# Reordering the span transfers and the first root of a mixture step

## What was changed

On SP's queue the masks' load, with its wait for the second half of the mask products, moves from ahead of the spans' store and reload to behind them. On GpSimd the root of pair n + 2's variance moves from between the second and the third pair of gathers to ahead of the first. On DVE the variance moves from behind the expert logits to ahead of the second block of queries, and the shift that uses the root from between the two halves of the mask products to ahead of the first.

```diff
--- before.py
+++ after.py
@@ -621,11 +621,6 @@
                     else:
                         sp.wait_ge(oh_turned, at(sp, n + 2))
                     sp.dma_start(onehot_dram[:].rearrange("(r q) -> r q", q=PAIR), onehotT[32:48, :]).then_inc(oh_out, 16)
-                    if now:
-                        wait_all(sp, (oh_out, n * 16 + 32), (cme_ready, n * 2 + 2))
-                    else:
-                        sp.wait_ge(oh_out, at(sp, n * 16 + 32))
-                    sp.dma_start(masks[:].rearrange("p c e q -> p (c e q)"), onehot_dram[:].partition_broadcast(128)).then_inc(masks_in, 16)
                     for c in range(TOP):
                         if now:
                             wait_all(sp, (rel_ready, n * 2 + c + 3), (bias_in[c], n * 64 + 64))
@@ -638,6 +633,11 @@
                         else:
                             sp.wait_ge(span_out[c], at(sp, n * 16 + 32))
                         skew(c)
+                    if now:
+                        wait_all(sp, (oh_out, n * 16 + 32), (cme_ready, n * 2 + 2))
+                    else:
+                        sp.wait_ge(oh_out, at(sp, n * 16 + 32))
+                    sp.dma_start(masks[:].rearrange("p c e q -> p (c e q)"), onehot_dram[:].partition_broadcast(128)).then_inc(masks_in, 16)
 
             load_tokens(0, ha[:, 0], ha_in[0])
             load_tokens(1, ha[:, 1], ha_in[1])
@@ -734,24 +734,23 @@
                 ahead2, ahead, now, late = stages(k)
                 if k is None or 0 <= k - 2 < pairs:
                     scatter(n - 2, par)
+                if ahead2:
+                    pool.wait_ge(veA_ready, at(pool, n + 3))
+                    if k is None or k >= -1:
+                        pool.wait_ge(src_ready, at(pool, n + 2))
+                    pool.sem_inc(pool_turn, 1)
+                    nc.gpsimd.tensor_tensor(rsA[:].rearrange("p a b -> p (a b)"), veA[:].rearrange("p a b -> p (a b)"), neghalf[0:TT, 0:6], ALU.pow).then_inc(rsA_ready, 1)
                 if ahead:
                     pool.wait_ge(qidx_ready, at(pool, n + 2))
                     if now:
                         pool.wait_ge(qt_done, at(pool, n * 2 + 2))
-                for s in range(3):
-                    if ahead:
+                    for s in range(3):
                         for j in ((0, 1), (), (2,))[s]:
                             pool.wait_ge(q_out[j], at(pool, n * 16 + 32))
                         pool.sem_inc(pool_turn, 1)
                         for c in range(TOP):
                             pool.indirect_dma_start(qg[:, c, s, :].bitcast(U32), None, query_dram[:, :],
                                                     bass.IndirectOffsetOnAxis(ap=qidx[:, 3 * c + s:3 * c + s + 1], axis=0)).then_inc(q_got[c], 16)
-                    if s == 1 and ahead2:
-                        pool.wait_ge(veA_ready, at(pool, n + 3))
-                        if k is None or k >= -1:
-                            pool.wait_ge(src_ready, at(pool, n + 2))
-                        pool.sem_inc(pool_turn, 1)
-                        nc.gpsimd.tensor_tensor(rsA[:].rearrange("p a b -> p (a b)"), veA[:].rearrange("p a b -> p (a b)"), neghalf[0:TT, 0:6], ALU.pow).then_inc(rsA_ready, 1)
                 if now:
                     pool.wait_ge(veB_ready, at(pool, n + 1))
                     nc.gpsimd.tensor_tensor(rsB[:, :], veB[:, :], neghalf[0:TT, 0:3], ALU.pow).then_inc(rsB_ready, 1)
@@ -1488,6 +1487,9 @@
                 if ahead:
                     take_queries(n, 0, k)
                     two_experts(n)
+                if ahead2:
+                    source_variance(n + 2, par)
+                if ahead:
                     take_queries(n, 1, k)
                     two_gates(n, par, k)
                 if now:
@@ -1496,17 +1498,15 @@
                     take_queries(n, 2, k)
                 if late:
                     expert_logits(n - 1)
-                if ahead2:
-                    source_variance(n + 2, par)
                 if late:
                     choose(n - 1)
+                if ahead2:
+                    source_shift(n + 2, k)
                 if now:
                     masked(n, 0, k)
                 if ahead:
                     clipped(n + 1, 0)
                     clipped(n + 1, 1)
-                if ahead2:
-                    source_shift(n + 2, k)
                 if now:
                     masked(n, 1, k)
                 if ahead:
```

## The program it belongs to

```python
gates = _topk_gates(x @ gate_w, KA)
q = (jnp.einsum('bsd,edh->bseh', x, q_w) + q_b) * HD ** (-0.5)
k = x @ k_w + k_b
v = x @ v_w + v_b
scores = jnp.einsum('bqeh,bkh->beqk', q, k)
rel_s = jnp.einsum('bqeh,rh->beqr', q, rel_table)
rel_idx = jnp.clip(pos[None, :] - pos[:, None], -MAXP, MAXP) + MAXP
scores = scores + jnp.take_along_axis(rel_s, rel_idx[None, None], axis=-1)
p = jax.nn.softmax(scores, axis=-1)
ctx = jnp.einsum('beqk,bkh->bqeh', p, v)
out = jnp.einsum('bqeh,ehd,bqe->bqd', ctx, o_w, gates)
```

## The kernel as it stood

| | |
|---|---|
| median of 3 runs | 3878.36 us (3872.01 to 3883.67) |
| the profiled execution | 3882.82 us, span 3881.0 us |
| TensorE (PE) busy | 3037.3 us, 78% |
| VectorE (DVE) busy | 2445.3 us, 63% |
| GpSimd (POOL) busy | 962.8 us, 25% |
| chain that ended last | DMA 18%, PE 13%, POOL 8%, DVE 8% |
| of it, store of the spans | 6% |
| of it, reload of the spans | 4% |
| the masks' load | x32, 1320.0 KB each, 6.7 us to landing |
| the spans' store | x64, 493.5 KB each, 9.1 us to landing |

### Its profile

How to read it: one execution, slowest core, us unless ns; L and a number is a source line. 1 busy time by engine, 2 the same in 40 slices (tenths; PEclk the granted TensorE clock), 3 DMA queues, 4 the chain that set the end, 5 groups by cost and what they waited for, 6 DMA issues and landing times.

```text
span 3881.0 us, 61178 instructions
## 1 busy us (share of the span) xinstructions
PE 3037.3 (78%) x20957; PEld 2046.7 (53%) x20957; DVE 2445.3 (63%) x6063; ACT 1606.8 (41%) x5581; POOL 962.8 (25%) x1063
## 2 busy tenths in 40 slices
PE   3589999999999999778888888888888886488200
PEld 2445555555555555456556566656666665366100
DVE  3557777777777777646666666666666665666433
ACT  2256556665566665523233233332332332377100
POOL 0100000000000000022333333322333332466677
PEclk9878888888888888888888998998989988799655
DMA  6100010000000000133434444444444442365565
GB/s 172 44 15 22 22 31 24 22 22 22 27 28 22 23 22 23 29 107 113 117 118 130 130 130 130 128 128 124 126 128 116 126 124 84 113 183 183 164 165 163
DMA packets 241954, 349.18 MB, mean 90 GB/s; under 512 B 40155, under 2 KB 202519, under 8 KB 237423
## 3 DMA queue, kind: packets, MB, share of 16 engines
q1 hardware_dynamic: 199151, 263.87, 23.0%
q0 software_dynamic: 39360, 79.55, 7.3%
q10 hardware_dynamic: 3136, 1.84, 0.2%
HBM read 189.13 MB, written 155.96 MB: 89 GB/s over the span
## 4 chain that ended last, share of the span: by engine, by line
DMA 18%; PE 13%; POOL 8%; DVE 8%; issue 7%; SPq 2%; ACT 1%; DVEq 0%; POOLq 0%
DMA rel_span<-arena 6%; POOL arena L785 4%; DMA arena<-rel_span 4%; DMA expert_queries<-arena 3%; PE bank_p L1864 3%; DMA arena<-routed_rows,rowi 2%; PE bank_c L1864 2%; DMA arena<-expert_queries,qidx 2%; PE wide L1857 2%; POOL arena L747 2%; PE wide L1893 2%; DVE arena L1318 1%; SPq L597 1%; POOL rsA L754 1%; DVE arena L1419 1%
## 5 line engine op out<-in xcount | busy, mean ns | idle before, releaser
L861 ACT ACTIVATE arena<-arena 128x165 f32<-128x165 f32 x1536 | 645.7, 424 | 185.5 <-DVE arena L1224 185.3
L1218 DVE TENSOR_TENSOR arena<-wide,decay 128x990 f32<-128x990 f32 x256 | 302.5, 1182 | 227.4 <-PE wide L1711 225.8
L703 POOL COPY arena<-arena 128x192 f32<-128x192 f32 x128 | 40.9, 350 | 1321.6 <-DVE arena L1240 1321.6
L1857 PE MATMUL wide<-ow,arena 128*110 128x256 f32 x1536 | 356.3, 394 | 3.3 <-DVEq L1423 3.3
L1857 PEld LDWEIGHTS wide<-ow,arena 128*110 128x110 f32 x1536 | 277.1, 182 | 82.1 <-issue 12.4
L747 POOL DMA_INDIRECT arena<-expert_queries,qidx x192 | 203.5, 1060 | 402.2 <-DMA expert_queries<-arena 340.5
L1224 DVE TENSOR_REDUCE arena<-arena 128x6 f32<-128x990 f32 x256 | 300.0, 1172 | 0.1
L861 ACT ACTIVATION_READ_ACCUMULATOR arena<-arena 128x1 f32 x1536 | 291.1, 190 | 0.0
L1864 PE MATMUL bank_p<-qw,arena 128*110 128x512 f32 x384 | 226.4, 721 | 81.5 <-DVE arena L1318 81.5
L1711 PE MATMUL wide<-arena 32*128 32x165 f32 (+1 forms) x4096 | 230.4, 388 | 0.0
L757 POOL TENSOR_TENSOR rsB<-veB,neghalf 110x3 f32<-110x3 f32 x32 | 49.2, 1536 | 679.6 <-DVE veB L1472 679.6
(11 more groups left out here) (270 smaller groups left out, 6581.0 us busy)
## 6 DMA issues: line engine op xcount, KB each, us to landing
expert_queries<-arena SPq DMA_DIRECT2D x96, 440.0 KB
masks<-onehot_rows SPq DMA_DIRECT2D x32, 1320.0 KB, 6.7
rel_span<-arena SPq DMA_DIRECT2D x64, 493.5 KB, 9.1
expert_rows<-arena SPq DMA_DIRECT2D x180, 128.0 KB
arena<-h_rows SPq DMA_DIRECT2D x64, 330.0 KB
h_rows<-arena SPq DMA_DIRECT2D x32, 330.0 KB
arena<-rel_span SPq DMA_DIRECT2D x128, 82.5 KB
resid_rows<-resid SPq DMA_DIRECT2D x32, 330.0 KB
```

Source lines behind the costliest of these rows:

```text
L861: last = nc.scalar.activation(row, row, ACT.Exp, bias=lmax[:, place, 3 * (j % 2) + s:3 * (j % 2) + s + 1], scale=1.0, accum_out=sums[:, s, ...
L1218: nc.vector.tensor_tensor(lsc[:, place].rearrange("p s (h k) -> p h s k", h=2), both, same, ALU.mult).then_inc(ls_taken, 1)
L1857: i = mm(ACC[j // 2][0:TT, (j % 2) * D:(j % 2 + 1) * D], lhs(j), rhs, start=seq_start and j != 1, stop=last_, skip_group_check=True)
```

## Measured

Change in run time: -4.6%.

The changed kernel takes 3700.67 us (median of 4, 3686.22 to 3705.29) beside 3876.6 us for the kernel before in the same rounds: a ratio of 0.9538, 95% interval 0.9508 to 0.9569, about 176 us less. The profiled execution took 3686.22 us, its span is 3684.4 us.

A forecast was written before the change was run, and what follows sets the result against it. TensorE, nearly full otherwise, was taken to bound the step; 2.6 + 1.4 = 4.0 us a step, times 32 steps, is 128 us: 3878 - 128 = 3750 us, 8 times in 10 between 3690 and 3815.

The forecast's parts named there:

- The wait of the score addition moves from the DMA to TensorE: DVE's score addition in a mixture step: the bias lands by about 2195, before TensorE's scores; query additions come about 4 us earlier.
- The size of it, 2.6 us a step: TensorE's idle time for the query additions, 57.1 us in about 22 steps, counted as a gain of 2.6 us a step.
- The root leaves the chain, 1.4 us a step: GpSimd's root, 1.37 us between the gathers, leaves the chain; counted as a gain of 1.4 us a step.
- a possible loss: Moved variance, 1.00 us in its first part alone, stands ahead of DVE's second query block and can delay the gathers.
- The mis-sized term: the clock: TensorE will run less often at the lower clock after a wait; more gain possible, no size given, not in the sum.
- The strongest way to a slower kernel: Late masks' load shares DMA engines with reloads, bias no earlier; variance adds 1.0 us a step: about 3910 us; slower 0.05.

## Review

### Why the prediction was right, and which term was mis-sized

**The main cause.** The change takes away two waits of TensorE in every mixture step, nearly independent of each other, and with them much of the time that TensorE ran at its lower clock. One wait stood before the matmuls that make the next pair's queries, and came from the bias, which landed late; the other was for the queries that GpSimd gathers. Over 31 steps a step went from 50.1 to 43.9 us: the wait before the query matmuls fell by 2.2 us (2.6 to 0.4), the wait for the gathered queries by 1.1 us (2.6 to 1.5), smaller waits by 0.2 us, and the busy time for the same matmuls by 2.7 us (43.2 to 40.6), the granted clock rising from 0.90 to 0.95. With the spans' transfers put first and nothing else changed the kernel took 0.975 of the time before; with root, variance and shift moved and the transfers left, 0.980; the product is 0.955, and both together took 0.954.

**The wait of the score addition moves from the DMA to TensorE: right.** I forecast that the bias, which VectorE adds to the scores, would land before the scores. After the change the score addition's idle time in these steps, 35.4 us, is all TensorE's; before, 158.3 of 169.6 us were the reload's. I named two reasons, a store of the spans that starts some 5 us late behind SP's wait for the mask products, and a store that takes 8.29 us behind the masks' 1.3 MB. Both were there, and taking away either was enough: with the masks' load cut to 82.5 KB and its wait left the store still started 5.7 us late but landed in 4.9 us, and the kernel took 0.974; with the mask products done earlier and the 1320 KB still ahead, the store started at once and took 8.1 us, and the kernel 0.975. The Trainium skill's page "DMA: Bandwidth & Descriptors", section "Queues, rings and completion order", says that each DMA engine consumes the descriptors of one ring in order. This trace agrees, with the store at 9.1 us behind the masks' load and 4.2 ahead of it.

**The size of it, 2.6 us a step: right as a wait.** 2.2 us were measured. With the transfers alone the wait at the query matmuls went to nothing, but 0.6 us came back at the gathers, 2.6 to 3.3.

**The root leaves the chain, 1.4 us a step: the reason too simple, the size partly luck.** I took the root's own 1.37 us on GpSimd, between the gathers, as the gain. The wait for the gathers fell by 1.1 us, but that is 0.6 us more with the new order of the transfers (2.64 to 3.26) and 1.7 us less with what moved on GpSimd and VectorE (3.26 to 1.53). The root moved behind the gathers, on top of the transfers, gave 0.970 where the transfers alone gave 0.975, and the early variance alone 0.978; both together gave 0.951. So the early variance, which I had listed only as a possible loss, is needed for the gain. The place of the shift, and whether the root is ahead of the gathers or behind them, don't matter (0.951 in both runs).

**The mis-sized term: the clock.** I left it out of the sum and said only that more was possible. It gave 2.7 us a step, 82 us over 31 steps, against 4.0 us a step for all that I counted; the waits that I counted gave 3.3. That is why about 176 us were gained where 128 were forecast. That the shorter busy time is the clock's shows in the product of the two, which hardly changed: 43.2 x 0.90 = 38.9 us before, 40.6 x 0.95 = 38.6 after. Both waits have their share in it: the query matmuls, behind the first, became shorter by 44.5 us over the 31 steps, and the matmuls from the turning of the gathered queries to the outputs, behind the second, by 39.5 us (summed by group; groups overlap a little). That the clock follows from the wait was tested apart from any change in the transfers or the root: with the transfers first and sixteen matmuls done twice ahead of the gathers, the wait there fell from 3.3 to 1.6 us, the granted clock rose from 0.92 to 0.94, the busy time without the extra work fell from 41.7 to 40.8 us a step, and the kernel went from 0.975 to 0.963 although it did more; the 48 output matmuls behind the gathers were slow (436 ns or more in the mean, 381 otherwise) in none of 30 steps, in place of 8. The Trainium skill's page "TensorE: Matmul & The Clock Gate", section "HAM oscillation — how this bites in real kernels", describes waits for a DMA that put TensorE back to its lower clock in each round of a loop. Here it is not each round. In the kernels before and changed and the nine runs together, 330 steps, the wait for the gathered queries was 1.4 us or less in 120, and behind none of these were the relative-score or the output matmuls slow; it was 2.4 us or more in 210, and behind it the relative-score matmuls were slow (359 ns or more, 281 otherwise) in 152 and the outputs too in 56 of them.

**The strongest way to a slower kernel: didn't come.** I feared that the masks' load, now late, would hold the reload of the bias, and that the variance would lengthen every step by 1.0 us. The masks' load, issued last, lands in 8.2 us instead of 6.7, but no wait of the mask products for it shows; and the variance holds the third block of queries by only 0.4 us a step.

**What stays open.** That the early variance and the root out of the gathers act only together is measured, and explained in part. The long wait for the gathered queries (2.4 us or more) comes in 30 of 30 steps with the transfers first, in 30 with the early variance added, in 25 with the root moved behind the gathers, and in 7 with both. From the start of the first to the end of the last, GpSimd's six gathers took 9.3 us with the transfers first, 9.2 with the early variance and 8.4 with the root moved, where the fifth took 1.75 us in the mean; with both they took 7.8 us and the fifth 1.16. In the last two kernels 27 gathers took over 1.5 us, and while each of these ran one of VectorE's mask products began; but one began during many shorter gathers too, so why these took longer isn't shown. Nor is it shown why the outputs behind a long wait were slow in 16 of 25 steps with the root moved and in 8 of 30 with the transfers alone. The busy time was no shorter with the root moved, 42.0 us a step against 41.7.

### What to carry to other kernels

A transfer that the next step waits for should not stand behind one that waits for late work on the same queue: look at what the queue's head waits for, and at the bytes ahead. Two waits of the bounding engine that end on different things are worth counting separately, since one change can remove each without the other. On TensorE, count a short repeated wait with what the matmuls behind it lose at the lower clock, and read that from all steps, with the wait and without it, not from one pair of steps. Two moves that bring little each may bring much together; count in how many steps the wait is left.

### What the hardware showed that was not expected

More work made the kernel faster: 480 extra matmuls in the 31 steps, 53.6 us of TensorE's time, put where it waited for the gathers, took the stage from 1436.5 to 1411.6 us, on a chip where the kernel before was the slower one (3879.8 us against 3850.21). The clock's share of the gain was of the size of the waits' own: in the changed kernel 2.7 us of the 6.2 us a step. And equal waits did not end alike: in two steps of the changed kernel TensorE had waited 1.82 and then 0.9 us for the gathered queries, and the same 54 matmuls behind took 16.21 us in one and 12.01 us in the other.
